# Attention front of a decoder kernel: mask matmuls by a flag, wavelet residual and bias off TensorE, normalization on ScalarE

### What does this kernel compute?

```python
qkv = query @ W_qkv.T + b_qkv
q = qkv[..., :D].reshape(B, L, H, Dh).transpose(0, 2, 1, 3)
v = qkv[..., 2 * D:].reshape(B, L, H, Dh).transpose(0, 2, 1, 3)
cq = _haar_wavedec(q, M)
cv = _haar_wavedec(v, M)
...
a = prod[0]
for d in prod[1:]:
    a = _haar_idwt_step(a, d)
return out @ W_out.T + b_out
...
logits = logits + neg[:, None, :, :]     # neg = (1 - mask) * -1e9
attn = jax.nn.softmax(logits, axis=-1)
attn = attn * group_prob[:, None, :, :]
...
x = _layernorm(x + _L0_attn_ref(...), axis=-1)
x = _layernorm(x + _L0_xattn_ref(x, ctx_1024, ctx_1024, fside, mask, ...), axis=-1)
x = _layernorm(x + _L0_ffn_ref(...), axis=-1)
```

### What was edited?

The front's last three chunks (those with sweeps) become two programs on TensorE, with and without mask matmuls, chosen by the flag as in the main part. The bias and residual of the wavelet layer leave TensorE: GpSimd adds the bias (broadcast to 128 rows by its load) to x, and VectorE adds that to the projection from PSUM into SBUF, where the statistics are taken. ScalarE normalizes the rows (scale and offset per row). The root's reciprocal and the offset move behind the chunk's jobs on VectorE. The copy of the transposed x no longer waits for the projection of two chunks before; the next load of x waits for GpSimd's addition. The first mask load is issued after the first projection's ScalarE work, and the front ends with one exponential on ScalarE.

```diff
-                act.wait_ge(wav_ready, c - 1)
                 act.activation(xT[u], wav_x[:, :], ACT.Copy).then_inc(xT_copied, 1)
                 if c + 2 < CHUNKS:
+                    act.wait_ge(based_ready, c + 1)
                     load_x(c + 2)
...
+            def add_bias_o(c):
+                u = c % 2
+                pool.wait_ge(xin_loaded[u], 16 * (c // 2 + 1))
+                if c == 0:
+                    pool.wait_ge(wav_loaded, 16 * 8)
+                if c >= 2:
+                    pool.wait_ge(summed_ready, c - 1)
+                pool.tensor_tensor(based[u][:, :, :], xin[u][:, :, :], bias_o.unsqueeze(1).to_broadcast([P, TT, P]), ALU.add)\
+                    .then_inc(based_ready, 1)
...
             def prologue():
+                for c in range(4):
+                    add_bias_o(c)
                 rest_q(0, front_prepared)
+                add_bias_o(4)
                 rest_k(0, 0, front_prepared)
                 split_q(0)
                 rest_k(0, 1, front_prepared)
                 split_k(0, 0)
+                add_bias_o(5)
                 split_k(0, 1)
+                add_bias_o(6)
+                add_bias_o(7)
...
+            def normalize(c):
+                u = c % 2
+                act.wait_ge(rstd_ready, 2 * c + 2)
+                if c >= 2:
+                    act.wait_ge(x1_stored[u], 16 * (c // 2))
+                for t in range(TT):
+                    last = act.activation(x1[u][:, t, :], summed_x[u][:, t, :], ACT.Identity, scale=rstd[:, t:t + 1], bias=offset[:, t:t + 1])
+                last.then_inc(x1_ready, 1)
...
-                load_mask(0)
                 act.wait_ge(made, 3)
                 project(0)
+                load_mask(0)
                 project(1)
...
                     store_x1(c)
+                act.activation(std, eps.to_broadcast([P, TT]), ACT.Exp)
...
-            def normalize(c):
+            def statistics(c):
                 u = c % 2
                 dve.wait_ge(wav_ready, c + 1)
+                dve.wait_ge(based_ready, c + 1)
+                if c >= 2:
+                    dve.wait_ge(x1_ready, c - 1)
+                dve.tensor_tensor(summed_x[u][:, :, :], ps_o[:, :].rearrange("p (t d) -> p t d", t=TT), based[u][:, :, :], ALU.add)\
+                   .then_inc(summed_ready, 1)
+                dve.wait_ge(summed_ready, c + 1)
                 for t in range(TT):
-                    last = dve.bn_stats(stats[:, t, :], ps_o[:, t * P:(t + 1) * P])
+                    last = dve.bn_stats(stats[:, t, :], summed_x[u][:, t, :])
...
+            def invert(c):
                 dve.wait_ge(std_ready, c + 1)
+                if c:
+                    dve.wait_ge(x1_ready, c)
                 dve.reciprocal(rstd, std).then_inc(rstd_ready, 1)
...
-                    last = dve.tensor_scalar(x1[u][:, t, :], ps_o[:, t * P:(t + 1) * P], mv[:, t, 0:1], rstd[:, t:t + 1],
-                                             ALU.subtract, ALU.mult)
-                last.then_inc(x1_ready, 1)
+                dve.wait_ge(rstd_ready, 2 * c + 1)
+                dve.scalar_tensor_tensor(out=offset, in0=mv[:, :, 0], scalar=-1.0, in1=rstd, op0=ALU.mult, op1=ALU.mult)\
+                   .then_inc(rstd_ready, 1)
...
             def finish(c):
-                u = c % 2
                 pe.wait_ge(mixed_ready, c + 1)
                 if c:
-                    pe.wait_ge(x1_ready, c)
+                    pe.wait_ge(summed_ready, c)
                 for t in range(TT):
                     tile = slice(t * P, (t + 1) * P)
-                    pe.matmul(ps_o[:, tile], mixed[u][:, tile], wav_wT[:, 2, :], start=True, stop=False)
-                    pe.matmul(ps_o[:, tile], ones[0:1, :], bias_o, start=False, stop=False)
-                    last = pe.matmul(ps_o[:, tile], xT[u][:, tile], ident[:, :], start=False, stop=True)
+                    last = pe.matmul(ps_o[:, tile], mixed[c % 2][:, tile], wav_wT[:, 2, :], start=True, stop=True)
                 last.then_inc(wav_ready, 1)
...
+            def front_outline(add_mask):
+                for c in range(UNMASKED, CHUNKS):
+                    begin(c)
+                    prepare(CHUNK_JOBS[c], add_mask)
                 job(side_prepared["top0"], "top0", 0, 0, 0)
                 for k in range(C.EARLY):
-                    sweep(0, 1, 0, k, True)
+                    sweep(0, 1, 0, k, add_mask)
                 pe.wait_ge(qv_copied, 2 * CHUNKS)
-                pe.wait_ge(x1_ready, CHUNKS)
+                pe.wait_ge(summed_ready, CHUNKS)
...
+            with nc.body("x_next_0", valid_engines=PE_ONLY):
+                pe.wait_ge(general_made, 1)
+                pass_wait(pe, passed)
+                any_mask = pe.to_reg(pe.value_load(general[0][0:1, 0:1]))
+                pe.br_ne(any_mask, 0, on_true="x_masked_0", on_false="x_plain_0")
```

More of the change, by code:

```diff
@@ L123 @@
               (9, 10, 11, 12, 13, 14, 15, "f4"))
+UNMASKED = next(c for c, jobs in enumerate(CHUNK_JOBS) if 0 in jobs)
 ASIDE = ("bias", "count", "total", "v0", "v1", "v2", "v3", "top0")
@@ L228, in cross_pass @@
         wqv_c, w_c, coef = carve(2 * WM), carve(WM), carve(WM)
-        bias_q, bias_v, bias_o, eps = carve(1), carve(1), carve(P, rows=1), carve(1)
+        bias_q, bias_v, bias_o, eps = carve(1), carve(1), carve(P), carve(1)
         xin = [carve(TT, P) for _ in range(2)]
@@ L238, in cross_pass @@
         mixed = [carve(CH) for _ in range(2)]
-        stats, mv, std, rstd = carve(TT, 6), carve(TT, 2), carve(TT), carve(TT)
+        stats, mv, std, rstd, offset = carve(TT, 6), carve(TT, 2), carve(TT), carve(TT), carve(TT)
+        based = [carve(TT, P) for _ in range(2)]
+        summed_x = [carve(TT, P) for _ in range(2)]
         x1 = [carve(TT, P) for _ in range(2)]
@@ L256, in cross_pass @@
         stats_ready, var_ready, std_ready, rstd_ready = [s.sem(n) for n in ("stats_ready", "var_ready", "std_ready", "rstd_ready")]
+        based_ready, summed_ready = s.sem("based_ready"), s.sem("summed_ready")
         x1_ready, x1_stored = s.sem("x1_ready"), [s.sem(f"x1_stored{u}") for u in range(2)]
@@ L685, in project @@
                 act.wait_ge(xT_ready, c + 1)
-                if c >= 2:
-                    act.wait_ge(wav_ready, c - 1)
                 act.activation(xT[u], wav_x[:, :], ACT.Copy).then_inc(xT_copied, 1)
                 if c + 2 < CHUNKS:
+                    act.wait_ge(based_ready, c + 1)
                     load_x(c + 2)
@@ L700, in root @@
                 act.activation(std, mv[:, :, 1], ACT.Sqrt, bias=eps).then_inc(std_ready, 1)
+            def normalize(c):
[6 more added lines that the diff above has]
+                last.then_inc(x1_ready, 1)
             def store_x1(c):
+                normalize(c)
                 act.wait_ge(x1_ready, c + 1)
@@ L710, in prologue @@
                        (bias_q, column(b_qkv[0:D])), (bias_v, column(b_qkv[2 * D:3 * D])),
-                       (bias_o, b_out.rearrange("(a m) -> a m", a=1))]
+                       (bias_o, row_bcast(b_out))]
                 for k, w in enumerate((weight_q, weight_v)):
@@ L971, in prologue @@
                         wavelet(c + 1)
-                    normalize(c)
+                    statistics(c)
                     if c == 0:
@@ L985, in prologue @@
                             add_bias(side_prepared[name], int(name[1]), 0)
+                    invert(c)
                 join(0, 0)
@@ L1180, in finish, with begin, prepare @@
             def finish(c):
-                u = c % 2
                 pe.wait_ge(mixed_ready, c + 1)
                 if c:
-                    pe.wait_ge(x1_ready, c)
+                    pe.wait_ge(summed_ready, c)
                 for t in range(TT):
                     tile = slice(t * P, (t + 1) * P)
-                    pe.matmul(ps_o[:, tile], mixed[u][:, tile], wav_wT[:, 2, :], start=True, stop=False)
-                    pe.matmul(ps_o[:, tile], ones[0:1, :], bias_o, start=False, stop=False)
-                    last = pe.matmul(ps_o[:, tile], xT[u][:, tile], ident[:, :], start=False, stop=True)
+                    last = pe.matmul(ps_o[:, tile], mixed[c % 2][:, tile], wav_wT[:, 2, :], start=True, stop=True)
                 last.then_inc(wav_ready, 1)
+            def begin(c):
+                if c + 2 < CHUNKS:
+                    turn_x(c + 2)
+                finish(c)
+                if c + 2 < CHUNKS:
+                    project(c + 2)
+            def prepare(jobs, add_mask):
+                for name in jobs:
+                    if name == 0:
+                        pe.wait_ge(made, 6)
+                        pe.wait_ge(ones_placed, 16 * 6)
+                    if isinstance(name, int):
+                        sweep(0, 0, 0, name, add_mask)
+                    else:
+                        job(side_prepared[name] if name in SIDE else front_prepared[name], name, 1 if name[:4] == "ctxn" else 0, 0)
             def prologue():
@@ L1205, in prologue @@
                 project(1)
```

(23 more changed lines are left out.)

### Where does the old version spend its time?

How to read it: one execution, slowest core, us unless ns; L and a number is a source line. 1 busy time by engine, 2 the same in 40 slices (tenths; PEclk the granted TensorE clock), 3 DMA queues, 4 the chain that set the end, 5 groups by cost and what they waited for, 6 DMA issues and landing times. The chain is left out here.

```text
span 2189.0 us, 44024 instructions
## 1 busy us (share of the span) xinstructions
PE 2010.7 (92%) x15930; PEld 791.0 (36%) x15930; DVE 1727.3 (79%) x3041; ACT 1392.0 (64%) x2573; POOL 1500.6 (69%) x712
## 2 busy tenths in 40 slices
PE   6899999999999999999999999999999999599998
PEld 4532323233323233333332323233323232276766
DVE  5857878787888787878888878888878887388876
ACT  2307676767676767676767676767777767344443
POOL 0108888888888888888889888888888989300000
PEclk7859999999999999999999999999999999799999
DMA  3312322323232323222223232323232210200000
GB/s 97 102 39 76 78 81 70 85 66 90 63 91 65 89 73 80 76 79 74 77 72 80 69 82 68 82 67 83 67 85 64 69 33 7 58 16 19 11 10 10
DMA packets 112370, 142.33 MB, mean 65 GB/s; under 512 B 19102, under 2 KB 89072, under 8 KB 112160
## 3 DMA queue, kind: packets, MB, share of 16 engines
q1 hardware_dynamic: 81242, 74.75, 14.3%
q10 hardware_dynamic: 30278, 62.73, 9.8%
q0 software_dynamic: 640, 2.10, 0.2%
HBM read 76.75 MB, written 6.29 MB: 38 GB/s over the span
## 5 line engine op out<-in xcount | busy, mean ns | idle before, releaser
L573 POOL TENSOR_TENSOR x_weights<-x_weights,x_gate_T 128x1024 f32<-128x1024 f32 x576 | 1350.6, 2370 | 319.4 <-ACT x_weights L752 318.7
L802 DVE TENSOR_REDUCE x_top<-x_ps_r 128x2 f32<-128x800 f32 (+1 forms) x1024 | 994.4, 988 | 295.4 <-PE x_ps_r L1047 284.5
L752 ACT ACTIVATE x_weights<-x_ps_s 128x512 f32<-128x512 f32 x1664 | 903.7, 596 | 428.6 <-PE x_ps_s L1063 419.9
L1080 PE MATMUL x_ps_o<-x_weights,x_values 128*32 128x512 f32 x6656 | 886.6, 605 | 22.1 <-ACT x_o_sb L668 21.8
L1047 PE MATMUL x_ps_r<-x_k_aug,x_q_aug 57*128 57x400 bf16 (+1 forms) x2048 | 362.0, 338 | 4.0 <-DMA x_k_aug<-x_row_bf 2.5
L1063 PE MATMUL x_ps_s<-x_q_aug,x_k_aug 60*128 60x256 bf16 x3328 | 326.0, 274 | 23.4 <-ACT x_weights L752 9.7
L1063 PEld LDWEIGHTS x_ps_s<-x_q_aug,x_k_aug 60*128 60x128 bf16 x3328 | 110.4, 95 | 592.0 <-ACT x_weights L752 421.5
L1017 DVE TENSOR_TENSOR x_weights<-x_weights,x_ps_g 128x1024 f32<-128x1024 f32 x256 | 309.9, 1210 | 16.6 <-ACT x_weights L752 16.6
L1080 PEld LDWEIGHTS x_ps_o<-x_weights,x_values 128*32 128x32 f32 x6656 | 133.1, 108 | 209.6 <-issue 134.5
L1401 POOL DMA_DIRECT2D out_dram<-moe_res x8 | 6.2, 773 | 293.7 <-DVE moe_res L1622 293.7
L1476 ACT ACTIVATE moe_hT<-moe_ps_h,moe_b 128x512 f32<-128x512 f32 x128 | 87.8, 686 | 140.2 <-PE moe_ps_h L1409 140.2
(11 more groups left out here) (181 smaller groups left out, 1469.9 us busy)
## 6 DMA issues: line engine op xcount, KB each, us to landing
x_k_aug<-x_k_part SPq DMA_DIRECT2D x896, 52.0 KB
x_nat<-in_mask_BxSxS_ik_dram ACTq DMA_DIRECT2D x16, 1601.0 KB, 8.9
x_nat<-in_fside_BxSxS_dram ACTq DMA_DIRECT2D x16, 1601.0 KB, 9.7
x_ctx_nat<-in_ctx_dram SPq DMA_DIRECT2D x16, 768.0 KB
x_q_aug<-x_q_part SPq DMA_DIRECT2D x224, 32.0 KB
x_q_aug<-x_top_part SPq DMA_DIRECT2D x192, 2.0 KB
x_dram<-x_weights ACTq DMA_DIRECT2D x8, 256.0 KB, 2.3
x_x_q<-x_dram SPq DMA_DIRECT2D x16, 128.0 KB, 2.2
```

The lines of the kernel that those rows point to most:

```text
L573: pool.tensor_tensor(w[:, :, 0:SQ], w[:, :, SQ:], gate_T[:, t, :].unsqueeze(1).to_broadcast([P, HG, SQ]), ALU.mult)\
L752: act.activation(w[:, 2 * e:2 * e + 2, SQ:], ps_s[e][:, :].rearrange("p (h q) -> p h q", h=2), ACT.Exp).then_inc(exp_ready, 1)
L802: dve.tensor_reduce(top4[:, :, :].rearrange("p (e i) h -> p e i h", e=2)[:, :, j * QT + qt, part], bank_pair(m)[:, :, 0:PART[part]], AX_X, ...
L1080: last = pe.matmul(ps_o[32 * j:32 * j + 32, :], values[u][:, t, (DH + 1) * h:(DH + 1) * h + 32], ring(u, g, t)[:, place, :], start=(t == 0 ...
```

### How long did it take before?

| what | value |
|---|---|
| time, median of 3 (lowest to highest) | 2192.81 us (2189.29 to 2195.22) |
| the profiled execution's own time; its span | 2190.65 us; 2189.0 us |
| mean granted TensorE clock | 0.966 |
| busy TensorE / VectorE / ScalarE / GpSimd | 92% / 79% / 64% / 69% |
| granted clock in the first four slices of the page (tenths, slices of 54.7 us) | 7, 8, 5, 9 |
| score matmuls of the main part (L1063) | 3,328, which is one for each of 16 x 4 x 13 tiles x 4 |
| sweep products (L1047) | 2,048 |

### Did it help?

Change in run time: -1.7%.

The kernel after takes 2154.11 us (median of 4 runs, 2152.5 to 2156.25), against 2192.68 us beside it: a ratio of 0.983, interval 0.9811 to 0.9849, so 38.6 us faster.

A forecast was written before the change was run, and what follows sets the result against it. TensorE was taken to bound the front's second half; some 52 us leave it, but VectorE takes over, so the front ends 28 us earlier, at about 133 us, with the main part unchanged: 2165 us, range 2153 to 2182.

The forecast's parts named there:

- TensorE bounds the front's second half: Front before the first score matmul: TensorE busy 18.02 of 20 us at clock 0.52, VectorE 13.90, waiting 8.40 for the last projection.
- TensorE's removed work: Front: bias and residual matmuls, taken as 30 us, and mask matmuls, 22 us, leave TensorE, together some 52 us.
- the bias and residual: Front, 8 chunks: their matmuls take 5.2 us a chunk, about 42 us, taken as 30 because the clock is sometimes higher.
- VectorE takes over: Front: not all of the some 52 us removed from TensorE reaches the end, because VectorE becomes the bound.
- some 112 us of work: VectorE's work in the front, from a load of about 0.7 over 161 us; the change hardly alters it.
- The waits that would remain: Front, between chunks: ScalarE gets four activations a chunk and stands until GpSimd's addition; GpSimd may slow VectorE; no size given.
- four operations against one addition: VectorE in the front: four row operations a chunk go, one addition from PSUM comes, so its work hardly changes.
- The feared standstill of ScalarE behind GpSimd's addition: Front, between chunks: ScalarE stands still until GpSimd's addition lets it load x; no size given.
- The front's end: First score matmul of the main part: put at about 133 us, 28 us earlier than 161.15 us.
- The way to the other side: Clock stays near 0.5 into the main part: 60 us at half speed cost some 30, ending about 2198 us; slower 0.03.
- The main part moves with it unchanged: Main part, after the front: should start earlier with the front's end and otherwise stay the same.

### Why was the prediction right, and 11 us too careful?

The main cause of the outcome is that TensorE lost matmuls for whose results VectorE had to wait in the first 161 us. The change brought the main part's first score matmul, which ends this front, from 161.2 to 121.8 us, 39.4 us earlier. With the mask matmuls and two matmuls of the bias's and the residual's shapes put back on TensorE and the rest of the change kept, it moved back to 151.7 us, 29.9 of the 39.4 us, in the one trace of that kernel; by the times (2180.0 us, ratio to the kernel before 0.9925 against 0.983 with the whole change) about 21 us came back. The rest belongs to the normalization: put back on VectorE as well, together with its wait for ScalarE's root, it moved the first score matmul from 151.7 to 162.1 us and the time to 2192.8 us (ratio 0.9991, interval 0.9971 to 1.0011), so nothing of the gain was left.

- That TensorE bounds the front's second half was right: in the kernel before VectorE waited 14.7 us for the chunks' projections and 13.9 us for the products of the sweeps (pieces of logits whose maximum it takes), and both waits all but vanished (2.1 us and none).
- TensorE's removed work was forecast at 52 us and measured at 67.9 (busy to the first score matmul 134.03 us, then 66.18). The low side was the bias and residual: worked out as 42 us from one tile at the low clock, then cut to 30 for stretches at a higher clock; in the trace of the kernel before these matmuls were busy 20.4 and 20.5 us, together 40.9, so the first figure was the better one. The granted clock averaged 0.71 over the whole front. The miss is larger than what it did to the sum: put back, this work cost the front 29.9 us, and the rest of it stood beside VectorE's own.
- That VectorE takes over was right, and here is the term that was mis-sized: the prediction took "some 112 us of work" from the load of 0.7 in the window from 100 to 120 us and said that the change hardly alters it. VectorE's work was 100.0 us before and 93.6 after. One window does not stand for the front: from 120 to 140 us, where VectorE waited for the last projection, its load was 0.4. The waits that would remain were named and not sized; an end at 133 us leaves 21 us for them, and they came to 28.2 (121.8 less 93.6). So the work was 18.4 us too high and the waits 7 us too low, and that the two partly cancel is luck.
- Moving the row normalization to ScalarE, and VectorE's reciprocal of the root behind the chunk's other jobs, was booked as four operations against one addition, and as a danger, not as a gain. It was worth 10.4 us of the front with the matmuls back on TensorE and 14.6 us when it alone was taken away (by the ratios some 14 and 10 us of the time): the four operations had taken 10.9 us over 8 chunks, and the wait for the root, which stood ahead of the chunk's jobs, 14.1 us, of which 5.8 stayed once the jobs ran ahead of it.
- The feared standstill of ScalarE behind GpSimd's addition happened once with weight, 9.5 us during the first chunk, where in the kernel before ScalarE had stood 9.65 us for that chunk's projection. TensorE waited 23.0 us in all for ScalarE's copies of the transposed x (5.3 before). TensorE had the room: VectorE's waits for the projection stayed at 2.1 us.
- The front's end was put at 133 us and came at 121.8; those 11.2 us are about the whole miss (2165 against 2154.1).
- The way to the other side, a clock that stays low into the main part, did not come about: the window from 140 to 160 us already shows 1.00, as the window from 180 to 200 us does in the kernel before.
- "The main part moves with it unchanged" held but for some microseconds: 2.3 us were lost where ScalarE waited once for rows of the keys to land, and by the attention's last gate product the lead was 33.1 us in the profiled executions, after TensorE had waited for such rows once more.

### What carries over to other kernels?

Where two engines take turns, sum the waits of the one that will bound the stage next, by what released them, over the whole stage. That sum, and what the change takes off this engine's own work, is the most that it can bring; the work removed from the other engine is not. Here the three waits were 42.7 us and 6.4 us of work went, and the front came 39.4 us earlier; TensorE had lost 67.9 us of work. The engine's own busy time is the floor. A wait for another engine's small result costs the engine its whole length where nothing stands ready; moved behind work that is ready it costs what that work doesn't cover (the wait for the root: 14.1 us before, 5.8 after). A busy share read from one window is not the stage's.

### What did the runs show of the hardware?

TensorE's busy column can be full while it is held at the lower of its two clock levels. With the mask matmuls and two matmuls a tile put back on TensorE, the windows from 100 to 140 us read (length, busy us and instructions of TensorE, its weight loads, VectorE, ScalarE and GpSimd, granted clock, DMA share, GB/s):

```profile
100.00:120.00 20.00, 20.00 (x59) 10.60 (x59) 10.56 (x30) 3.33 (x8) 0.00 (x0) 0.50 0.07 21
120.00:140.00 20.00, 19.58 (x51) 6.94 (x50) 10.44 (x24) 2.60 (x7) 0.00 (x0) 0.50 0.02 5
```

20.00 us of 20 busy at a granted clock of 0.50, the lower level of 1.2 GHz; the kernel before shows 0.52 from 100 to 120 us at 18.02 us busy. With the normalization alone put back the clock was 0.50 over the same 40 us too, at 9.60 and 11.74 us busy. In the main part of every kernel here the clock comes back to 1.00. What brings it back no run here shows; a full busy column is no sign of the higher level, and the clock has to be read beside it.

A subtraction on VectorE can stand still beside GpSimd. The timeline of VectorE in the kernel after, one line of the program at two times:

```profile
47.60 0.42 DVE L939 TENSOR_TENSOR x_weights<-x_weights 128x256 f32<-128x256 f32 x1
...
60.00 1.98 DVE L939 TENSOR_TENSOR x_weights<-x_weights 128x256 f32<-128x256 f32 x1
```

and what GpSimd was doing:

```profile
59.79 1.91 POOL L556 TENSOR_TENSOR x_k_part<-x_k_f,x_k_part 128x832 bf16<-128x832 f32 x1 [2.44 <-ACT x_k_part L671]
```

The same 128x256 subtraction took 0.42 us alone and 1.98 us while GpSimd's ran. The Trainium skill's page "SBUF — State Buffer" (SBUF: two separate sides) says of the two engines' shared port pair that it is an exclusive lock held for a whole instruction, and that a VectorE operation with two SBUF inputs meets it against a GpSimd operation that reads SBUF; the trace agrees (GpSimd's subtraction ended at 61.70 us, VectorE's at 61.98). Six of the eight additions that the change gives GpSimd, of some 1.27 us each, did VectorE no such harm: they ran beside its row statistics, which have one SBUF input, and a chunk's four took 0.87 us there as they did with GpSimd idle.
